# The penalty of a pruned attention with keys on the partitions: scans over queries in place of triangular matrix products

### Which function is being tuned?

```python
B, T = 2, 1024; H, hd = 16, 64
att = jnp.einsum('bhqd,bhkd->bhqk', q, k) * (1.0 / math.sqrt(hd))
att = jnp.where(causal[None, None], att, neg_inf)
S = jnp.maximum(att[:, 0], 0.0)
keepS = (i[None, :] != 0) & (i[:, None] != i[None, :])
S = jnp.where(keepS[None], S, 0.0)
S_shifted = jnp.roll(S, 1, axis=-2).at[:, 0, :].set(0.0)
FF = jnp.cumsum(S_shifted, axis=-2)          # over queries
att = att - FF[:, None]
FF_mod = jnp.where(causal[None], FF, jnp.inf)
sorted_idx = jnp.argsort(FF_mod, axis=-1)    # the smallest are kept, then softmax over them
```

### What was edited?

Keys go on the partitions. Block b has the keys of tile b and the queries from b * 128 on, so its width falls from 1024 to 128. TensorE computes the scores with `kT` as weights; ScalarE does the ReLU (its scale is a vector with 0 for key 0 in block 0) and writes `srelu`; VectorE cuts the diagonal block and runs a scan along the queries into `sums`, a free part of `prob`. TensorE transposes the 128x128 pieces into PSUM, ScalarE copies them into `pen` with one strided instruction, and VectorE adds the large number to the diagonal block. GpSimd has no part any more.

```diff
--- before.py
+++ after.py
@@ -136,36 +136,18 @@
 def penalty_stage(nc, m, loads):
     GATE = m.ps[:, 7, 0:E0]
-    with signals(nc, "qk_done qk_ready att_done relu_ready summed past_ready pen_ready ch gate_sq gate_ss "
-                     "gate_root") as (
-            qk_done, qk_ready, att_done, relu_ready, summed, past_ready, pen_ready, chs, gate_sq, gate_ss,
-            gate_root):
+    with signals(nc, "qk_done qk_ready att_done relu_ready cut_ready scanned first_zero turned pen_copied pen_ready ch "
+                     "gate_sq gate_ss gate_root") as (
+            qk_done, qk_ready, att_done, relu_ready, cut_ready, scanned, first_zero, turned, pen_copied, pen_ready, chs,
+            gate_sq, gate_ss, gate_root):
+        sums = [m.prob[:, s, :] for s in range(2)]
+        def width(b):
+            return T - b * P
         with nc.Block() as block:
             block.sync(loads)
-            @block.scalar
-            def _(act):
-                nc.scalar.activation(m.gate_sq, m.gateT[:], ACT.Square).then_inc(gate_sq, 1)
-                act.wait_ge(gate_ss, 1)
-                nc.scalar.activation(m.gate_sq, GATE, ACT.Sqrt).then_inc(gate_root, 1)
-            @block.gpsimd
-            def _(pool):
-                nc.gpsimd.memset(m.past[:], 0.0).then_inc(past_ready, 1)
-                for t in range(NT - 1):
-                    w = P * (t + 1)
-                    pool.wait_ge(summed, t + 1)
-                    pool.wait_ge(past_ready, t + 1)
-                    nc.gpsimd.tensor_tensor(m.past[:, 0:w], m.past[:, 0:w], m.srelu[:, t % 2, 0:w],
-                                            ALU.add).then_inc(past_ready, 1)
             @block.tensor
             def _(pe):
@@ -177,35 +159,63 @@
                 pe.wait_ge(gate_sq, 1)
                 nc.tensor.matmul(GATE, m.ones[:], m.gate_sq, start=True, stop=True).then_inc(gate_ss, 1)
                 pe.wait_ge(qk_ready, 4)
-                pe.wait_ge(gate_root, 1)
-                def att(t):
-                    w = P * (t + 1)
-                    if t >= 2:
-                        pe.wait_ge(relu_ready, t - 1)
-                    for a in range(0, w, HALF):
-                        b = min(w, a + HALF)
-                        ins = nc.tensor.matmul(m.ps[:, 2 * (t % 2) + a // HALF, 0:b - a],
-                                               m.qT[0:HD0, t * P:(t + 1) * P], m.kT[0:HD0, a:b], start=True, stop=True)
+                def att(b):
+                    if b >= 2:
+                        pe.wait_ge(relu_ready, b - 1)
+                    for a in range(0, width(b), HALF):
+                        e = min(width(b), a + HALF)
+                        ins = nc.tensor.matmul(m.ps[:, 2 * (b % 2) + a // HALF, 0:e - a], m.kT[0:HD0, b * P:(b + 1) * P],
+                                               m.qT[0:HD0, b * P + a:b * P + e], start=True, stop=True)
                     ins.then_inc(att_done, 1)
+                def turn(b):
+                    pe.wait_ge(scanned, b + 1)
+                    pe.wait_ge(first_zero, b + 1)
+                    if b == 1:
+                        pe.wait_ge(gate_root, 1)
+                    if b >= 2:
+                        pe.wait_ge(pen_copied, b - 1)
+                    for i in range(NT - b):
+                        q = (b + i) * P
+                        ins = nc.tensor.transpose(m.ps[:, 4 + 2 * (b % 2) + i // 4, i % 4 * P:(i % 4 + 1) * P],
+                                                  sums[b % 2][:, q:q + P], m.ident[:])
+                    ins.then_inc(turned, 1)
                 att(0)
-                for t in range(NT):
-                    w = P * (t + 1)
-                    if t + 1 < NT:
-                        att(t + 1)
-                    pe.wait_ge(relu_ready, t + 1)
-                    pe.wait_ge(past_ready, t + 1)
-                    if t >= 2:
-                        pe.wait_ge(pen_ready, t - 1)
-                    for a in range(0, w, HALF):
-                        b = min(w, a + HALF)
-                        bank = 4 + 2 * (t % 2) + a // HALF
-                        nc.tensor.matmul(m.ps[:, bank, 0:b - a], m.before[:], m.srelu[:, t % 2, a:b],
-                                         start=True, stop=False)
-                        ins = nc.tensor.matmul(m.ps[:, bank, 0:b - a], m.ones[:], m.past[:, a:b],
-                                               start=False, stop=True)
-                    ins.then_inc(summed, 1)
+                att(1)
+                for b in range(NT):
+                    if b + 2 < NT:
+                        att(b + 2)
+                    turn(b)
+            @block.scalar
+            def _(act):
+                nc.scalar.activation(m.gate_sq, m.gateT[:], ACT.Square).then_inc(gate_sq, 1)
+                act.wait_ge(gate_ss, 1)
+                nc.scalar.activation(m.gate_sq, GATE, ACT.Sqrt).then_inc(gate_root, 1)
+                def relu(b):
+                    act.wait_ge(att_done, b + 1)
+                    if b >= 2:
+                        act.wait_ge(scanned, b - 1)
+                    o = 2 * (b % 2) * HALF
+                    nc.scalar.activation(m.srelu[:, b % 2, b * P:T], m.psf[:, o:o + width(b)], ACT.Relu,
+                                         scale=m.minus_kept[:, 0:1] if b == 0 else -1.0).then_inc(relu_ready, 1)
+                def copy(b):
+                    act.wait_ge(turned, b + 1)
+                    o = (4 + 2 * (b % 2)) * HALF
+                    nc.scalar.activation(m.pen[:, b:NT, b * P:(b + 1) * P],
+                                         m.psf[:, o:o + width(b)].rearrange("p (t k) -> p t k", k=P),
+                                         ACT.Copy).then_inc(pen_copied, 1)
+                relu(0)
+                relu(1)
+                for b in range(NT):
+                    if b + 2 < NT:
+                        relu(b + 2)
+                    copy(b)
             @block.vector
             def _(dve):
@@ -219,34 +229,33 @@
                                             m.qkvb[:, 1:2], None, ALU.add).then_inc(qk_ready, 1)
                 ch = Chain(dve, chs)
-                def relu(t):
-                    w = P * (t + 1)
-                    dve.wait_ge(att_done, t + 1)
-                    if t >= 2:
-                        dve.wait_ge(summed, t - 1)
-                        dve.wait_ge(past_ready, t)
-                    ch.link(nc.vector.tensor_scalar(m.srelu[:, t % 2, 0:w], m.psf[:, 2 * (t % 2) * HALF:2 * (t % 2) * HALF + w],
-                                                    -1.0, 0.0, ALU.mult, ALU.max))
-                    ch.link(nc.vector.tensor_tensor(m.srelu[:, t % 2, t * P:w], m.srelu[:, t % 2, t * P:w],
-                                                    m.below[:], ALU.mult))
-                    nc.vector.memset(m.srelu[:, t % 2, 0:1], 0.0).then_inc(relu_ready, 1)
-                relu(0)
+                def scan(b):
+                    first = b * P
+                    dve.wait_ge(relu_ready, b + 1)
+                    if b >= 2:
+                        dve.wait_ge(turned, b - 1)
+                    nc.vector.tensor_tensor(m.srelu[:, b % 2, first:first + P], m.srelu[:, b % 2, first:first + P],
+                                            m.before[:], ALU.mult).then_inc(cut_ready, 1)
+                    nc.vector.memset(sums[b % 2][:, first:first + 1], 0.0).then_inc(first_zero, 1)
+                    dve.wait_ge(cut_ready, b + 1)
+                    n = width(b) - 1
+                    nc.vector.tensor_tensor_scan(sums[b % 2][:, first + 1:T], bcast(m.ones[:, 0:1], P, n),
+                                                 m.srelu[:, b % 2, first:T - 1], 0.0, ALU.mult, ALU.add).then_inc(scanned, 1)
+                def hide_later(b):
+                    dve.wait_ge(pen_copied, b + 1)
+                    diag = m.pen[:, b, b * P:(b + 1) * P]
+                    nc.vector.tensor_tensor(diag, diag, m.later[:], ALU.add).then_inc(pen_ready, 1)
+                scan(0)
                 dve.wait_ge(gate_root, 1)
                 ch.link(nc.vector.tensor_scalar(m.gate_sq, m.gate_sq, 1e-12, None, ALU.max))
                 ch.link(nc.vector.reciprocal(m.gate_sq, m.gate_sq))
                 ch.add(nc.vector.tensor_tensor(m.gateT[:], m.gateT[:], m.gate_sq, ALU.mult))
-                for t in range(NT):
-                    w = P * (t + 1)
-                    if t + 1 < NT:
-                        relu(t + 1)
-                    dve.wait_ge(summed, t + 1)
-                    o = (4 + 2 * (t % 2)) * HALF
-                    if t:
-                        ch.add(nc.vector.tensor_copy(m.pen[:, t, 0:t * P], m.psf[:, o:o + t * P]))
-                    nc.vector.tensor_tensor(m.pen[:, t, t * P:w], m.psf[:, o + t * P:o + w], m.later[:],
-                                            ALU.add).then_inc(pen_ready, 1)
+                for b in range(1, NT):
+                    scan(b)
+                    hide_later(b - 1)
+                hide_later(NT - 1)
 def joff(t):
...
```

(10 more changed lines are left out.)

### Where does the old version spend its time?

How to read it: one execution, slowest core, us unless ns; L and a number is a source line. 1 busy time by engine, 2 the same in 40 slices (tenths; PEclk the granted TensorE clock), 3 DMA queues, 4 the chain that set the end, 5 groups by cost and what they waited for, 6 DMA issues and landing times. The chain is left out here.

```text
span 845.4 us, 15838 instructions; the slowest of 8 cores (837.2 to 845.4 us)
## 1 busy us (share of the span) xinstructions
PE 664.6 (79%) x5988; PEld 421.1 (50%) x5988; DVE 515.5 (61%) x1692; ACT 413.1 (49%) x956; POOL 100.6 (12%) x131
## 2 busy tenths in 40 slices
PE   4975888874378999999999999477555578757885
PEld 2442222222145767667667665347444356634773
DVE  3437999996896666666666672575522346334552
ACT  1017999997225555555555551243231344433542
POOL 1210000001631000000000000101000233004220
PEclk9687767676579999999999999689555578877886
DMA  3200000000000000000000000200000100030000
GB/s 90 45 26 1 25 13 26 13 12 20 1 0 10 2 11 2 10 11 1 10 2 2 1 1 2 81 2 2 4 4 3 31 0 1 1 96 15 1 1 6
DMA packets 11626, 12.36 MB, mean 15 GB/s; under 512 B 4248, under 2 KB 8992, under 8 KB 11552
## 3 DMA queue, kind: packets, MB, share of 16 engines
q1 hardware_dynamic: 11552, 11.36, 4.8%
HBM read 11.22 MB, written 0.13 MB: 13 GB/s over the span
## 5 line engine op out<-in xcount | busy, mean ns | idle before, releaser
L892 ACT ACTIVATE prob<-prob,nmax 128x512 f32<-128x512 f32 (+7 forms) x128 | 97.8, 767 | 64.4 <-DVE nmax L821 64.4
L821 DVE CUSTOM_DVE_ANT_0 prob<-ps,pen 128x512 f32<-128x512 f32 (+7 forms) x128 | 90.6, 754 | 44.3 <-PE ps L742 44.3
L284 ACT ACTIVATE yT<-pen,cand 128x1024 bf16<-128x1024 f32 (+1 forms) x124 | 114.2, 924 | 0.6
L764 PE MATMUL ps<-ident,prob 128*128 128x128 f32 x576 | 80.8, 282 | 8.6 <-DVE pT L832 4.5
L832 DVE COPY pT<-ps 128x512 f32<-128x512 f32 (+1 forms) x104 | 66.1, 638 | 19.3 <-PE ps L764 17.7
L764 PEld LDWEIGHTS ps<-ident,prob 128*128 128x128 f32 x576 | 62.4, 142 | 26.0 <-issue 10.1
L310 DVE TENSOR_SCALAR_CACHE_REDUCE yT<-pen,cand 128x640 bf16<-128x640 f32 (+2 forms) x93 | 62.5, 697 | 0.4
L742 PE MATMUL ps<-kT,qT 64*128 64x512 f32 (+3 forms) x192 | 44.2, 585 | 20.8 <-DVE nmax L821 13.5
L558 PE MATMUL ps<-hid,pack 128*128 128x512 f32 x36 | 29.8, 923 | 23.7 <-DVE hid L469 23.6
L902 ACT ACTIVATE pT<-ps 128x512 f32<-128x512 f32 (+1 forms) x72 | 39.0, 552 | 13.9 <-PE ps L764 13.9
L1892 DVE CUSTOM_DVE_ANT_0 yT<-ps,band 128x192 f32<-128x192 f32 x48 | 17.1, 356 | 45.2 <-PE ps L1702 44.1
(11 more groups left out here) (367 smaller groups left out, 1327.4 us busy)
## 6 DMA issues: line engine op xcount, KB each, us to landing
pack<-in_packs SPq DMA_DIRECT2D x9, 256.0 KB, 2.6
wqkv<-in_wqkv SPq DMA_DIRECT2D x2, 768.0 KB, 5.9
srelu<-in_rope SPq DMA_DIRECT2D x2, 512.0 KB, 4.4
wst<-in_qkv_packs SPq DMA_DIRECT2D x4, 192.0 KB, 2.4
wqkv<-in_qkv_packs SPq DMA_DIRECT2D x4, 192.0 KB, 2.3
w<-in_w SPq DMA_DIRECT2D x2, 341.0 KB, 3.1
xp<-in_x SPq DMA_DIRECT2D x1, 512.0 KB, 3.8
wprojT<-in_wprojT SPq DMA_DIRECT2D x1, 512.0 KB
```

Of the source, the lines that this page charges most:

```text
L284: nc.scalar.activation(m.junk[:, joff(t):joff(t) + P * (t + 1)], m.pen[:, t, 0:P * (t + 1)], ACT.Sign, bias=m.candf[:, i:i + 1], scale=-1. ...
L764: ins = nc.tensor.transpose(o, src, m.ident[:])
L821: nc.vector.tensor_tensor_reduce(m.prob[:, n % 2 * 2 + h, at:at + w], m.psf[:, o:o + w], m.pen[:, t, 0:w], 1.0, 3.0e38, ALU.add, ALU.min, ...
L892: nc.scalar.activation(x, x, ACT.Exp, bias=m.nmax[:, q:q + 1], scale=-1.0, accum_out=m.esum[:, q:q + 1]).then_inc(probs_ready, 1)
```

### What were the times without the change?

| what | value |
|---|---|
| time, median of 3 runs | 845.68 us (843.7 to 859.85) |
| the profiled execution: its own time | 847.37 us |
| span of its slowest core (core 1); all cores | 845.4 us; 837.2 to 845.4 us |
| busy in the span: PE, DVE, ACT, POOL | 664.6, 515.5, 413.1, 100.6 us |
| penalty stage, first ReLU to last write of `pen` | 20.49 to 58.71 us |

### What happened to the run time?

The edit saved 1.0% of the run time.

The changed kernel took 834.42 us (median of 4 runs, 832.36 to 837.45) against 844.69 us before (4 runs): ratio 0.9897, 95% interval 0.9867 to 0.9927. One of the four runs before, 859.85 us, fell in a slower state of the chip and is left out of the ratio. The kernel is 1% faster, by 9 to 10 us.

The account below looks back on a forecast made before the run. The prediction took TensorE to bound the old 38 us stage; the new one would end near 49 us (TensorE's low rate) or 45 us (VectorE limiting). Giving back 9 to 14 of 845 us, it expected 835.5 us, range 829 to 842.

Parts of the forecast that it names:

- TensorE sets the pace of the old stage: From first ReLU to last mask addition, TensorE was held to set the pace: busy 34.3 of 37 us, VectorE 14.7.
- The old stage is 38 us long: The stretch between barriers, from the first ReLU at 20.5 us to the last mask addition's end at 58.7 us.
- The new stage ends near 49 us at the low rate: Walked block by block, scores and transposes sharing TensorE at its lower rate; near 45 us at the high rate, VectorE limiting.
- The stage gives back 9 to 14 us: Claimed gain of the changed stage, out of 38 us of the kernel's 845, leaning to TensorE's low rate.
- VectorE 17 us, ScalarE 5 us for each of its two passes, 0.42 to 2.27 us for a scan: New stage: VectorE's scans 10.7 us, 17 with masks and hand-overs; ScalarE's ReLU and copy about 5 us each, mostly beside scans.
- Later stages do not move: Stages after the changed one read the same tiles behind a barrier and should keep their times.
- The way to the other side: In the new stage each block's scan, transpose, copy and mask run serially: about 53 us instead of 38, kernel 860 us.

### Why was the prediction right in its sum and wrong in its terms?

The main cause of the outcome: the old stage ran at the pace of TensorE's columns. Per key column it had three float32 products, scores, a triangle and a matrix of ones, and TensorE was busy 26.5 of 30.6 us. The change replaces two of them by 36 transposes (5.7 us busy), and the stage then runs at the pace of VectorE and takes 19.2 us. With the product of the past alone left out, the old stage fell by 7.7 us, from 30.6 to 22.9 us. Another 2.8 us of the old stage were waits for GpSimd, which has no part in the new one. The 11.5 us that the stage gave back on a usual core are the whole gain of the kernel, 9 to 10 us of 845; no other stage became shorter by more than 0.4 us.

The forecast was 835.5 us; the kernel took 834.42 us. That it came within 1.1 us was luck, as two of its terms were wrong in opposite directions. Step by step:

- **TensorE sets the pace of the old stage.** Right, and shown: GpSimd's seven additions (8.8 us busy) left out gave only 2.8 us, and ReLU and copies moved from VectorE to ScalarE in the old stage gave nothing (30.6 us, kernel ratio 0.9978, interval 0.9946 to 1.001).
- **The old stage is 38 us long.** Wrong for seven of eight cores. The forecast read the slowest core, whose granted clock was 0.78 in the stage; it had 38.7 us, the median of all is 30.6 us. The page shows one core, and that core was the slowest because of this stage: without it, it was as fast as the fastest (806.6 us, the others 806.6 to 810.1). A look at the same stretch on the other cores would have shown it.
- **The new stage ends near 49 us at the low rate, which was held for likelier, or near 45 us at the high one.** Wrong, it ended at 39.6 us. TensorE had its higher clock of 2.4 GHz for all or nearly all of the stage (0.95 to 1.00 granted) on all eight cores, though it idled more: 14.7 of 19.2 us busy. The scores of the widest block took 2.0 us, where 3.4 had been put. A 512-column pass at the higher rate had been put at 0.39 us; of the four passes behind that figure two were 256 columns wide, and passes of 512 start every 0.43 us in the new stage. The transposes took 5.7 us, where 10 had been put for the lower rate. For the high rate, 45 us is what comes out when all 17 us of VectorE's work are added behind a start near 27 us that already holds the first scan. The work after the first scan, with its waits, was 13.3 us (26.26 to 39.57).
- **The stage gives back 9 to 14 us.** Right, 11.5 us, but by two errors that cancel: the old stage was read 8 us too long, and the new one 9 us at the low rate that was held for likelier, or 5 us at the high one.
- **VectorE 17 us, ScalarE 5 us for each of its two passes, 0.42 to 2.27 us for a scan.** Near: 15.05 us, 10.5 us together, 0.42 to 2.29 us. The split of the work is what makes the change pay: with ReLU and copy back on VectorE and the scans kept, the stage took 29.6 us and the kernel was as slow as before (ratio 0.9974, interval 0.9936 to 1.0013). Scans with the ReLU and the copies left on VectorE gained nothing for the kernel, and ReLU and copies on ScalarE beside the old products gained nothing either: the scans need a VectorE that keeps up, and a free VectorE needs fewer products.
- **Later stages do not move.** Right as far as can be told: experts 136.7 and 136.3 us, attention 314.7 and 314.8 us, the last part 176.5 and 176.6 us. The delta-rule stage differs by 2.0 us, within what it scatters between kernels that leave it alone (medians 130.4 to 136.8 us).
- **The way to the other side: no overlap of blocks, 860 us.** It did not come: VectorE was busy 15.05 of the last 15.99 us of the stage, so transposes and copies ran beside the scans. The reserve is small: with every transpose issued twice, 2.0 of 3.6 us showed.

Two places where the Trainium skill and the rows meet. Its page "FP8 and Floating Point Precision", section "TensorE Precision Notes", gives a true float32 product four passes through the array. By that, an estimate for 512 columns at 2.4 GHz is 4 x 512 / 2.4 = 853 ns; in the old stage a product, two recorded passes, starts 0.85 us after the one before it at full clock (45.31 to 46.16 us), so the trace agrees. The timeline of the kernel before, core 6, at the end of the stage:

```profile
42.20 2.07 POOL L167 TENSOR_TENSOR past<-past,srelu 128x896 f32<-128x896 f32 x1 [3.43 <-PE ps L206]
...
44.37 1.10 PE L204 MATMUL ps<-srelu,before 128*128 128x512 f32 x2 [2.26 <-issue]
45.31 1.02 PE L206 MATMUL ps<-past,ones 128*128 128x512 f32 x2
46.16 1.02 PE L204 MATMUL ps<-srelu,before 128*128 128x512 f32 x2
```

These rows show also the main place where GpSimd was waited for, 2.26 us until its widest addition had ended at 44.27 us. The other of the two places is the page "DVE: opcode table, instruction layouts, handler registers and perf-mode slots", section "Datapath and trigger behaviour", by which the built-in scan runs at half throughput. The trace agrees: a scan costs 2.08 ns for a column; VectorE's mask addition of 128 columns takes 0.28 us where a scan of 127 takes 0.42 us, and its old ReLU went from 0.29 us for 128 columns to 1.23 us for 1024, 1.04 ns for a column.

### What carries over to other kernels?

Before a stage's length goes into a sum, read that stretch on all cores beside its granted clock: the page is of the slowest core, and where TensorE sets the pace that core can be slow in just this stage. A running sum along a tiled axis cost TensorE here two wide float32 products for every column; with the axis turned onto the free dimension it is one scan on VectorE, a 128-column transpose and a copy, and it pays when VectorE's other passes can go to an idle ScalarE. When two engines hand work to each other, ask of each half of a change what it gives alone: here scans without ScalarE's help, and ScalarE's help without the scans, each left the kernel's time where it was.

### What was not expected of the hardware?

The granted clock fell to its lower level, 1.2 GHz, on single cores near the start of the old stage and stayed there through steady work. On core 1 of the kernel before it fell at 22.0 us, after three microseconds in which TensorE was busy 1.89 of 3.00 us, and it was 0.50 until about 35.6 us although TensorE was busy all of that time. With one product left out one core had 0.55 over the stage and seven 1.00. The rows give the stretch and its length, the busy time of TensorE, its weight loads, VectorE, ScalarE and GpSimd, and then the granted clock:

```profile
19.00:22.00 3.00, 1.89 (x12) 1.27 (x10) 2.12 (x8) 0.18 (x1) 0.00 (x0) 1.00 0.27 38
...
24.00:27.00 3.00, 3.00 (x6) 1.17 (x4) 0.98 (x5) 0.00 (x0) 0.72 (x1) 0.50 0.72 152
27.00:30.00 3.00, 3.00 (x5) 1.17 (x4) 1.04 (x3) 0.00 (x0) 0.00 (x0) 0.50 0.35 94
```

A stage at TensorE's pace then stretches, here from 30.6 to 38.7 us, with GpSimd's additions left out from 27.9 to 34.4 us, and with the one product left out from 22.9 to 37.9 us, and in all three cases that core was the slowest. A stage at VectorE's pace did not stretch: with ReLU and copies given back to VectorE the new stage took 29.6 us on all cores at 0.63 or 0.64. The changed kernel's stage had 19.1 to 19.3 us on all cores, so beside the 11.5 us it no longer has this spread. What makes the clock fall on one core and not on its neighbours, no run here shows: core 6 had the same start of the stage (busy 1.88 of 3.00 us from 18 to 21 us) and kept 1.00.

VectorE can also be held up by GpSimd. In the old stage its mask addition of 128 columns read PSUM and took 0.28 us, also beside GpSimd's additions. With ReLU and copies given to ScalarE there, it read SBUF instead and took 0.34 to 1.31 us, ending each of the seven times about 0.15 us after GpSimd's addition; with GpSimd idle it took 0.29 us. In the changed kernel, where it reads SBUF and GpSimd is idle, it takes 0.28 us.
